# Edge preparation inside the gated-graph stage, four scatter lanes in staggered steps, and tile compares cut to the lower tiles

## The chip, the core and the metric

The kernel runs on one core of one Trainium2 chip. The metric is the device time of one execution in microseconds (us). TensorE (PE) does matrix multiplies and its weight loads (PEld), VectorE (DVE) and ScalarE (ACT) work element by element, GpSimd (POOL) issues indirect DMAs, and SyncE (SP) issues plain DMAs. ACT also issues plain DMAs from its own queue.

## The reference, cut to what matters

Four stages run one after the other on 3125 nodes of width 256 and 53125 edges, sorted by their destination `dst`. Only the first one is touched:

```
edge_index = jnp.stack([src, dst])
h = layernorm(x)
for i in range(5):                         # LAYERS
    m = h @ weight[i]
    msgs = m[src] * edge_attr[:, None]
    agg = jax.ops.segment_sum(msgs, dst, num_segments=n_nodes)
    h = gru_cell(agg, h, w_ih, w_hh, b_ih, b_hh)
x = x + h
```

A mixture of six experts, an attention over the same edges and a switch of eight experts follow; the change leaves their code as it is.

## The kernel before

**The dense matrix.** The weighted edges are written into a dense matrix `a_dram` in DRAM (3200 rows by source, 3352 columns by destination), so that `agg` becomes a matrix multiply. The matrix is zeroed in eight column stripes (`zero_row`, `ZERO_COLS`), and then POOL scatters the weights with 416 indirect DMAs of 128 single elements each.

**Groups and weights.** The edges lie in 416 tiles of 128 edges; four tiles (`ST`) form a group, and there are `VS` = 104 groups. Edges with the same source and destination must be added, so `weigh(v)` compares the address of each edge of a tile with those of all 512 edges of its group (one DVE instruction per tile, with an accumulator) and writes the summed weights to `wt`. It reads the 512 addresses and weights of its group from `said`, which SP loads with one broadcast DMA per group into three buffers. An edge whose destination is cut by a group's border goes to an extra "virtual" column, so that different groups never write the same element.

**Order of the scatters.** POOL takes the groups in batches of `SG` = 8. Within a batch it issues row r = 0 of all eight groups, then row 1, and so on to row 3. Group k of a batch has its own semaphore, `landed[k]`, and a scatter waits for the landing of the one before it in its group, which was issued eight scatters earlier, and for its own weights (`weighed`).

**Preparation.** `phase_edges` is a block of its own ahead of all that: it loads the edges, makes addresses, the `need` table (how many groups a chunk of columns needs), the picking matrix and what the attention stage needs. A barrier ends it, and `phase_gated_gnn` begins with loads of `x` and the weights.

**Layer 0.** Columns are worked in `NCH` = 7 chunks of 448. `load_chunk(c)` on ACT waits until the groups that chunk c needs have landed, and then issues five ring loads and one of the virtual columns; PE multiplies (`gather`, `virtual`, `merge`), and `gates` does the GRU. The order of the chunks and the gates in layer 0 is the hand-written table `FIRST_LAYER`; ACT and PE both follow it in order. ACT waits for `b_ready`, the sum of the gate biases, ahead of the first `load_chunk`; in DVE's program that sum stands behind the last `weigh`. Gates of layer 0 wait for all weights (`weighed` = 416), since their scratch memory is the same. The later layers load the ring from SP.

Of the kernel before, what the change touches and what calls it, by code (L numbers as in the profile page):

```python
# [23 lines left out]
P = 128  # L24
# [25 lines left out]
ST, SG = 4, 8  # L50
SE = ST * P
VS = ET // ST
VB = NP
# [3 lines left out]
BC = 3  # L57
ZS, ZG = SG, VS // SG - 1
# [24 lines left out]
def open_shared(nc, ctx, a):  # L83
# [19 lines left out]
    s.stats = s.sb("stats", [TP, NT, 6])  # L103
    s.mv = s.sb("mv", [TP, NT, 2])
    s.rstd = s.sb("rstd", [TP, NT])
# [14 lines left out]


def phase_edges(nc, s, a):

    with ExitStack() as ctx:
        def sb(name, shape, dt=F32):
            return ctx.enter_context(nc.sbuf_tensor(name, shape, dt))
        raw_i = sb("raw_i", [P, 3, EC, P], I32)
        raw_f = sb("raw_f", [P, 4, EC, P])
        dst_e = sb("dst_e", [P, EC * P])
        base_f = sb("base_f", [P, EC * P])  # L130
        lead = sb("lead", [P, P])
        corner = sb("corner", [P, EC + 1])
        quarter = sb("quarter", [P, EC + 1])
        off = sb("off", [P, EC, P])
        key = sb("key", [P, EC, P])
        ones = sb("ones", [P, P])
        below, below_all = sb("below", [P, NCH]), sb("below_all", [1, NCH])
        below_out = sb("below_out", [P, EC * P])
        steps = sb("steps", [1, NCH, P])
        need_f = sb("need_f", [1, NCH + ZG])  # L140
        type_i, type_f = sb("type_i", [NT, TP], I32), sb("type_f", [NT, TP])
        typ, skip = sb("typ", [TP, NT]), sb("skip", [TP, TYPES])
        first_i, last_i, last_f = sb("first_i", [VS, 1], I32), sb("last_i", [1, ZG], I32), sb("last_f", [1, ZG])
        first_f = sb("first_f", [VS, 1])
        types_in, types_v, types_p, skipped = s.sem("e_types_in"), s.sem("e_types_v"), s.sem("e_types_p"), s.sem("e_skipped")
        cleared, loaded, converted = s.sem("e_cleared"), s.sem("e_loaded"), s.sem("e_converted")
        made, turned, copied = s.sem("e_made"), s.sem("e_turned"), s.sem("e_copied")
        ends_in, keyed, counted, summed, needed = (s.sem("e_" + n) for n in ("ends_in", "keyed", "counted", "summed", "needed"))
        one_hot = s.sem("e_one_hot")
        full = ET - 1 - (EC - 1) * P  # L150
        rest = E - (ET - 1) * P
        block = ctx.enter_context(nc.Block())

        @block.sync
        def _(sp):
            sp.wait_ge(cleared, 4)
            n = 0
            for k, name in enumerate(("src", "dst", "edge_type_8", "edge_weight")):
                to = raw_f[:, 3] if k == 3 else raw_i[:, k]
                for c in range(EC):  # L160
                    rows = P if c < EC - 1 else full
                    at = c * P * P
                    sp.dma_start(to[0:rows, c, :], a[name][at:at + rows * P].rearrange("(i p) -> i p", p=P)).then_inc(loaded, 16)
                    n += 16
                sp.dma_start(to[full:full + 1, EC - 1, 0:rest], a[name][(ET - 1) * P:E].rearrange("(i p) -> i p", i=1)).then_inc(loaded, 16)
                n += 16
            sp.dma_start(first_i[0:VS - 1, :], a["dst"][0:(VS - 1) * SE].rearrange("(v e) -> v e", e=SE)[:, 0:1], allow_slow_non_contiguous=True).then_inc(ends_in, 16)
            sp.dma_start(first_i[VS - 1:VS, :], a["dst"][(VS - 1) * SE:(VS - 1) * SE + 1].rearrange("(v e) -> v e", e=1)).then_inc(ends_in, 16)
            for g in range(ZG):
                at = (g + 1) * ZS * SE - 1  # L170
                sp.dma_start(last_i[:, g:g + 1], a["dst"][at:at + 1].rearrange("(v e) -> v e", e=1)).then_inc(ends_in, 16)
            sp.dma_start(type_i[:, :], a["node_type_4"].rearrange("(t p) -> t p", p=TP)).then_inc(types_in, 16)
            sp.dma_start(skip[:, :], a["L1_gnn_skip"].rearrange("(o t) -> o t", o=1).broadcast_to([TP, TYPES])).then_inc(types_in, 16)
            sp.wait_ge(loaded, n)
            sp.wait_ge(keyed, 4)
            for k, held in ((0, key), (1, raw_f[:, 3])):
                for c in range(EC):
                    rows = P if c < EC - 1 else full + 1
                    at = c * P * P
                    sp.dma_start(s.kw_dram[k:k + 1, at:at + rows * P].rearrange("o (i p) -> (o i) p", p=P), held[0:rows, c, :]).then_inc(s.kw_out, 16)  # L180
            sp.wait_ge(types_in, 32)
            sp.wait_ge(ends_in, 16 * (ZG + 2))
            sp.wait_ge(s.kw_out, 16 * 2 * EC)

        @block.scalar
        def _(act):
            act.wait_ge(cleared, 7)
            for k in range(2):
                if k:
                    act.wait_ge(s.zeroed, 16)  # L190
                act.dma_start(s.a_zero[:, :, ZERO_COLS[k][0]:ZERO_COLS[k][1]],
                              s.zero_row[:, 0:ZERO_COLS[k][1] - ZERO_COLS[k][0]].unsqueeze(1).to_broadcast([P, AR // P, ZERO_COLS[k][1] - ZERO_COLS[k][0]])).then_inc(s.zeroed, 16)
            act.wait_ge(types_in, 32)
            act.activation(skip[:, :], skip[:, :], ACT.Sigmoid).then_inc(skipped, 1)

        @block.gpsimd
        def _(pool):
            pool.memset(s.ident[:, :], 0.0).then_inc(made, 1)
            pool.memset(s.first_row[:, :], 0.0).then_inc(made, 1)
            pool.iota(s.iota_row[:, :], pattern=[[1, P]], base=0, channel_multiplier=0,  # L200
                      allow_small_or_imprecise_dtypes=True).then_inc(made, 1)
            pool.memset(lead[:, :], 0.0).then_inc(made, 1)
            pool.memset(ones[:, :], 1.0).then_inc(made, 1)
            pool.iota(corner[:, :], pattern=[[0, EC + 1]], base=0, channel_multiplier=1,
                      allow_small_or_imprecise_dtypes=True).then_inc(made, 1)
            pool.iota(steps[:, :, :], pattern=[[0, NCH], [SG * SE, P]], base=0, channel_multiplier=0,
                      allow_small_or_imprecise_dtypes=True).then_inc(made, 1)
            pool.iota(s.pick[:, :], pattern=[[1, NP]], base=0, channel_multiplier=0,
                      allow_small_or_imprecise_dtypes=True).then_inc(made, 1)
            pool.wait_ge(made, 8)  # L210
            pool.affine_select(out=s.ident[:, :], in_=s.ident[:, :], compare_op=ALU.not_equal, fill=1.0, base=0,
                               pattern=[[-1, P]], channel_multiplier=1).then_inc(made, 1)
            pool.affine_select(out=s.first_row[:, :], in_=s.first_row[:, :], compare_op=ALU.not_equal, fill=1.0, base=0,
                               pattern=[[0, P]], channel_multiplier=1).then_inc(made, 1)
            pool.affine_select(out=lead[:, :], in_=lead[:, :], compare_op=ALU.not_equal, fill=1.0, base=0,
                               pattern=[[-ST, P // ST], [0, ST]], channel_multiplier=1).then_inc(made, 1)

        @block.vector
        def _(dve):
            for k, fill in ((0, 0), (1, PAD_DST), (2, 0)):  # L220
                dve.memset(raw_i[:, k, EC - 1, :], fill).then_inc(cleared, 1)
            dve.memset(raw_f[:, 3, EC - 1, :], 0.0).then_inc(cleared, 1)
            dve.memset(s.eps[:, :], EPS).then_inc(cleared, 1)
            dve.memset(s.zero[:, :], 0.0).then_inc(cleared, 1)
            dve.memset(s.zero_row[:, :], 0.0).then_inc(cleared, 1)
            dve.wait_ge(loaded, 16 * 4 * (EC + 1))
            dve.tensor_copy(raw_f[:, 0], raw_i[:, 0]).then_inc(converted, 1)
            dve.tensor_copy(raw_f[:, 1], raw_i[:, 1]).then_inc(converted, 1)
# [7 lines left out]
            for c in range(NCH):  # L236
                if c:
                    dve.wait_ge(counted, c)
# [64 lines left out]
        def _(pe):  # L303
# [9 lines left out]
            for k in (1, 2):  # L313
                for c in range(EC):
                    mm = pe.transpose(s.bank[k][:, c * P:(c + 1) * P], raw_f[:, k, c, :], s.ident[:, :])
# [1820 lines left out]
```

## Time and profile before

| | |
|---|---|
| median of 3 runs | 5350.44 us (5343.92 to 5350.65) |
| the profiled execution | 5347.77 us, of which 5346.0 us are the span from first to last instruction |
| edge preparation (`phase_edges`) | 0 to 47 us |
| weights (`weigh`) on DVE | 70 to 441 us |
| scatters on POOL | 71 to 694 us |
| layer 0 on PE | 447.9 to 1015.5 us |

Times within the span count from its first instruction. The profiled execution is 2.7 us under the median. Layers 1 to 4 of this stage and the three later stages fill the other 4330 us.

### The profile page before, as it was taken

What the parts mean: (1) busy time and instruction counts of PE and PEld (TensorE: products, weight loads), DVE (VectorE), ACT (ScalarE), POOL (GpSimd) and SP (SyncE); (2) the same over time, 40 slices, a digit from 0 to 9 for tenths busy, and PEclk for the clock granted to TensorE, in tenths of its full rate; (3) what the DMA queues carried; (4) which work ended last, traced back from release to release, by engine and by line L of the source; (5) the groups of instructions that cost most, each with busy time, mean ns of one, the idle gap of its engine ahead of it and who ended that gap; (6) DMA issues with size and microseconds to landing.
All of it is one profiled execution on the core that took longest, in us unless ns stands there. A gap on an engine that the chain in (4) does not pass through costs nothing. (4 is left out here: it accounts for less than half of the span.)

```text
span 5346.0 us, 49892 instructions
## 1 busy us (share of the span) xinstructions
PE 4214.2 (79%) x13506; PEld 2463.9 (46%) x13506; DVE 1890.7 (35%) x5276; ACT 753.7 (14%) x1800; POOL 1293.6 (24%) x1317
## 2 busy tenths in 40 slices
PE   2105888999999999999969979996778356768494
PEld 1003444555455455555547765543444145554363
DVE  4792001000101100101143343225666777776203
ACT  1000011000101100100023322222333100001221
POOL 1677710000000000000000000006777167771202
PEclk7557999999999999999979999998898667678697
DMA  8985322223232233222310011227777233331232
GB/s 295 245 193 159 107 53 88 85 101 109 78 103 87 85 105 109 87 86 102 104 50 0 0 33 53 77 76 222 238 241 242 76 92 102 103 103 55 72 114 69
DMA packets 418139, 588.29 MB, mean 110 GB/s; under 512 B 73832, under 2 KB 360498, under 8 KB 417904
## 3 DMA queue, kind: packets, MB, share of 16 engines
q1 hardware_dynamic: 281026, 387.66, 22.9%
q0 software_dynamic: 59648, 115.52, 7.3%
q10 hardware_dynamic: 77358, 83.73, 5.3%
q8 instruction: 61, 1.00, 0.1%
q14 instruction: 46, 0.38, 0.0%
HBM read 474.25 MB, written 112.76 MB: 110 GB/s over the span
## 5 line engine op out<-in xcount | busy, mean ns | idle before, releaser
L1264 POOL DMA_INDIRECT c_rows<-k_dram,c_idx x416 | 394.3, 948 | 3093.9 <-ACT c_idx L1304 2929.7
L731 PE MATMUL bank<-a_ring,hr 128*128 128x448 f32 (+1 forms) x2100 | 817.9, 551 | 340.7 <-DMA a_ring<-a_dram 337.8
L731 PEld LDWEIGHTS bank<-a_ring,hr 128*128 128x128 f32 (+1 forms) x2100 | 404.5, 194 | 748.3 <-issue 737.5
L655 DVE SCALAR_TENSOR_TENSOR g_scratch<-bank,b_hh,g_scratch 128x448 f32<-128x448 f32 x70 | 47.9, 684 | 1765.5 <-PE bank L756 1765.5
L731 PE MATMUL bank<-a_ring,x 128*128 128x448 f32 (+1 forms) x1400 | 533.6, 542 | 2.9 <-ACT x L588 2.9
L1614 PE MATMUL bank<-d_sel,d_msg 128*128 128x128 f32 x1664 | 368.4, 378 | 170.2 <-DVE d_msg L1580 167.3
L525 POOL DMA_INDIRECT a_dram<-wt,addr x416 | 423.4, 1018 | 263.2 <-DVE g_scratch L646 144.9
L1562 POOL DMA_INDIRECT d_rows<-v_dram,d_idx x416 | 404.5, 972 | 244.6 <-ACT d_idx L1571 132.5
L1614 PEld LDWEIGHTS bank<-d_sel,d_msg 128*128 128x128 f32 x1664 | 301.9, 265 | 236.8 <-issue 236.8
L731 PEld LDWEIGHTS bank<-a_ring,x 128*128 128x128 f32 (+1 forms) x1400 | 264.9, 190 | 267.4 <-issue 263.5
L756 PE MATMUL bank<-hT,w_hh 128*128 128x448 f32 x840 | 350.6, 540 | 2.9 <-DVE g_scratch L659 2.9
L1363 PE MATMUL bank<-q_win,c_selT 128*128 128x256 f32 x832 | 290.0, 433 | 0.0
L1199 PE MATMUL bank<-wqkv,x_tile 128*125 128x512 f32 (+1 forms) x800 | 266.6, 492 | 18.5 <-ACT x_tile L1154 14.5
L1352 PE MATMUL bank<-ident,c_sel 128*128 128x128 f32 x417 | 135.2, 324 | 139.2 <-ACT c_selT L1287 87.2
L1343 DVE TENSOR_TENSOR c_prod<-c_rows,bank 128x256 f32<-128x256 f32 x416 | 173.1, 416 | 179.6 <-PE bank L1363 101.1
L756 PEld LDWEIGHTS bank<-hT,w_hh 128*128 128x128 f32 x840 | 155.9, 190 | 144.4 <-issue 138.7
L761 PE MATMUL bank<-x,w_in 128*128 128x448 f32 x504 | 210.0, 539 | 0.0
L1199 PEld LDWEIGHTS bank<-wqkv,x_tile 128*125 128x125 f32 x800 | 149.1, 189 | 131.8 <-issue 121.8
L646 DVE SCALAR_TENSOR_TENSOR g_scratch<-said,addr_f 128x512 f32<-128x512 f32 x276 | 189.2, 745 | 44.4 <-DMA said<-kw_dram 43.5
L1580 DVE TENSOR_TENSOR d_msg<-d_rows,alpha 128x256 f32<-128x256 f32 x416 | 175.6, 422 | 73.7 <-DMA d_rows<-v_dram,d_idx 72.8
L1352 PEld LDWEIGHTS bank<-ident,c_sel 128*128 128x128 f32 x417 | 61.9, 148 | 290.1 <-issue 132.2
L1588 DVE TENSOR_TENSOR aggT<-aggT,bank 128x256 f32 x416 | 172.7, 415 | 34.2 <-PE bank L1614 30.6
(320 smaller groups left out, 4823.1 us busy)
## 6 DMA issues: line engine op xcount, KB each, us to landing
a_ring<-a_dram SPq DMA_DIRECT2D x140, 1120.0 KB
q_win<-q_dram SPq DMA_DIRECT2D x416, 128.0 KB
a_ring<-a_dram ACTq DMA_DIRECT2D x35, 1120.0 KB
said<-kw_dram SPq DMA_DIRECT2D x69, 512.0 KB, 5.3
a_dram<-zero_row SPq DMA_DIRECT2D x6, 5600.0 KB
v_dram<-v_tab ACTq DMA_DIRECT2D x26, 968.0 KB
k_dram<-tab SPq DMA_DIRECT2D x25, 1000.0 KB
g_scratch<-kw_dram SPq DMA_DIRECT2D x35, 512.0 KB, 5.0
```

The lines of the kernel that those rows point to most:

```text
L525: pool.indirect_dma_start(out=s.a_flat, out_offset=bass.IndirectOffsetOnAxis(ap=s.addr[:, i:i + 1], axis=0), in_=wt[:, i:i + 1], in_offset ...
L646: dve.scalar_tensor_tensor(out=junk[:, i % 2, :], in0=said[v % BC][:, 0, :], scalar=s.addr_f[:, i:i + 1], in1=said[v % BC][:, 1, :], op0=A ...
L731: mm = pe.matmul(agg_bank[n % 2][f][:, 0:CH], hr[l % 2][0:m, t, f * P:(f + 1) * P], ring[0:m, (n * KGS + g) % AG, t % KG, :], start=(t == ...
L756: mm = pe.matmul(gate_bank[g % 3][:, 0:CH], w_hh[:, f, part * P:(part + 1) * P], hT[:, f, now], start=(f == 0), stop=(stop and f == FH - 1))
L761: mm = pe.matmul(gate_bank[g % 3][:, 0:CH], w_in[:, l, f, part * P:(part + 1) * P], agg_of(l, c, f), start=(start and f == 0), stop=(f == ...
L1199: i = pe.matmul(s.bank[2 * (y % 2) + part][0:TP, 0:hi - lo], x_tile[:, k, f, :], w[:, f, y, lo:hi], start=(f == 0), stop=(f == FH - 1))
L1264: pool.indirect_dma_start(out=rows[:, k, :], out_offset=None, in_=k_dram, in_offset=bass.IndirectOffsetOnAxis(ap=idx[:, k:k + 1], axis=0)) ...
L1352: pe.transpose(s.bank[k % 2][:, 0:P], sel[:, k % PSR, :], s.ident[:, :]).then_inc(turned, 1)
L1363: pe.matmul(s.bank[2 + k % PSR][:, 0:D], selT[:, k % PSR, :], q_win[:, k % QR, :], start=True, stop=True).then_inc(q_done, 1)
L1562: pool.indirect_dma_start(out=rows[:, k, :], out_offset=None, in_=v_dram, in_offset=bass.IndirectOffsetOnAxis(ap=idx[:, k:k + 1], axis=0)) ...
L1580: dve.tensor_tensor(msg[:, k % PSR, :].rearrange("p (h d) -> p h d", h=HEADS), rows[:, k, :].rearrange("p (h d) -> p h d", h=HEADS), alpha ...
L1614: mm = pe.matmul(s.bank[k % PSR][:, f * P:(f + 1) * P], msg[:, k % PSR, f * P:(f + 1) * P], sel[:, k % PSR, :], start=True, stop=True)
```

## The change

It has five parts. (1) `phase_edges` is gone as a block; its instructions stand inside `phase_gated_gnn`, the part that addresses need (`locate`) ahead of the first `weigh`, the rest between the weighs of groups 11 to 16 (`beside`), and its scratch lies in the memory of `s.hr1`. The twelve single loads of `last_i` become one strided load, and the edge loads are three per array. (2) `weigh` compares tile j of a group with tiles 0 to j only, so its four instructions read 128, 256, 384 and 512 columns instead of 512 each; a later tile's scatter overwrites with the full sum. (3) The bias sum is made after group 10. (4) The scatters go in 107 steps: a step issues row 0 of group `step`, row 1 of the group before, row 2 and row 3 of the ones before that, on `SG` = 4 lanes. (5) SP issues the zero stripes 2 to 7 at groups 4, 14, ..., 54 instead of 1, 3, ..., 11, and chunk 3 and chunk 4 stand one place later in `FIRST_LAYER`. The barrier between the two blocks goes away.

```diff
-ST, SG = 4, 8
+ST, SG = 4, 4
+LAG = 1
...
-FIRST_LAYER = (("agg", 0), ("agg", 1), ("agg", 2), ("agg", 3), ("gates", 0), ("agg", 4), ("gates", 1), ("rows", 0), ("gates", 2), ("rows", 1),
+FIRST_LAYER = (("agg", 0), ("agg", 1), ("agg", 2), ("gates", 0), ("agg", 3), ("gates", 1), ("rows", 0), ("agg", 4), ("gates", 2), ("rows", 1),
                ("agg", 5), ("gates", 3), ("rows", 2), ("gates", 4), ("rows", 3), ("agg", 6), ("gates", 5), ("rows", 4), ("gates", 6), ("rows", 5))
...
         @block.sync
         def _(sp):
+            sp.wait_ge(cleared_raw, 4)
+            load_edges(sp, "dst", raw_i[1], nodes_in)
+            load_edges(sp, "src", raw_i[0], nodes_in)
             sp.dma_start(hr[0][:, 0:NT - 1, :], a["x"][0:(NT - 1) * P, :].rearrange("(t p) f -> p t f", p=P)).then_inc(x_in, 16)
...
+            sp.wait_ge(keyed, 1)
+            store_words(sp, 0, key)
+            sp.wait_ge(kw_out, 16 * 4)
             for v in range(VS):
                 if v >= BC:
                     sp.wait_ge(weighed, (v - BC + 1) * ST)
                 sp.dma_start(said[v % BC][:, :, :], s.kw_dram[:, v * SE:(v + 1) * SE].rearrange("(o k) n -> o k n", o=1).broadcast_to([P, 2, SE])).then_inc(said_in[v % BC], 16)
-                if v % 2 == 1 and 2 + v // 2 < len(ZERO_COLS):
+                if v % 10 == 4 and 2 + v // 10 < len(ZERO_COLS):
+                    zero_columns(sp, 2 + v // 10)
...
         @block.gpsimd
         def _(pool):
-            for b in range(VS // SG):
...
-                for r in range(ST):
-                    for k in range(SG):
-                        v = b * SG + k
-                        i = v * ST + r
-                        if b or r:
-                            pool.wait_ge(landed[k], 16 * (b * ST + r))
-                        pool.wait_ge(weighed, i + 1)
-                        pool.indirect_dma_start(out=s.a_flat, out_offset=bass.IndirectOffsetOnAxis(ap=s.addr[:, i:i + 1], axis=0),
-                                                in_=wt[:, i:i + 1], in_offset=None).then_inc(landed[k], 16)
+            for step in range(VS + LAG * (ST - 1)):
+                if step < VS:
+                    if step % SG == 0:
+                        b = step // SG
...
+                    pool.wait_ge(weighed, (step + 1) * ST)
+                for r in range(ST):
+                    v = step - LAG * r
+                    if 0 <= v < VS:
+                        i = v * ST + r
+                        if v >= SG or r:
+                            pool.wait_ge(landed[v % SG], 16 * (v // SG * ST + r))
+                        pool.indirect_dma_start(out=s.a_flat, out_offset=bass.IndirectOffsetOnAxis(ap=addr[:, i:i + 1], axis=0),
+                                                in_=wt[:, i:i + 1], in_offset=None).then_inc(landed[v % SG], 16)
...
             def weigh(v):
...
-                    dve.scalar_tensor_tensor(out=junk[:, i % 2, :], in0=said[v % BC][:, 0, :], scalar=s.addr_f[:, i:i + 1], in1=said[v % BC][:, 1, :],
+                    n = (i - v * ST + 1) * P
+                    dve.scalar_tensor_tensor(out=junk[:, i % 2, 0:n], in0=said[v % BC][:, 0, 0:n], scalar=addr_f[:, i:i + 1], in1=said[v % BC][:, 1, 0:n],
...
+            locate()
             dve.wait_ge(x_in, 32)
+            beside = {10: add_biases, 11: count_below, 12: name_relations, 13: bound_chunks, 14: pick_first, 15: by_edge, 16: windows}
             for v in range(VS):
                 weigh(v)
                 if v < 2 * GT:
                     (measure if v % 2 == 0 else scale)(v // 2)
-            dve.wait_ge(w_loaded, 16 * (LAYERS + 4))
-            dve.tensor_tensor(b_sum[:, :], b_ih[:, :], b_hh[:, :], ALU.add).then_inc(b_ready, 1)
+                elif v in beside:
+                    beside[v]()
```

On POOL, in the middle of the scatters before the change, each scatter waits for its weights and for one of eight semaphores in turn (`g_landed0` to `g_landed7`; a row is one instruction, and each signals the semaphore that it waits for):

```order
L525 DMA a_dram<-wt,addr 10726400x1 [waits g_weighed,g_landed2]
L525 DMA a_dram<-wt,addr 10726400x1 [waits g_weighed,g_landed3]
L525 DMA a_dram<-wt,addr 10726400x1 [waits g_weighed,g_landed4]
L525 DMA a_dram<-wt,addr 10726400x1 [waits g_weighed,g_landed5]
L525 DMA a_dram<-wt,addr 10726400x1 [waits g_weighed,g_landed6]
L525 DMA a_dram<-wt,addr 10726400x1 [waits g_weighed,g_landed7]
L525 DMA a_dram<-wt,addr 10726400x1 [waits g_weighed,g_landed0]
L525 DMA a_dram<-wt,addr 10726400x1 [waits g_weighed,g_landed1]
```

The semaphore of a scatter here last rose eight rows earlier. On POOL after the change, two steps of four scatters, with the table load that opens every fourth step between them (`need` says which zero stripes must be there):

```order
L405 DMA a_dram<-wt,addr 10726400x1 [waits g_landed3,g_weighed]
L405 DMA a_dram<-wt,addr 10726400x1 [waits g_landed2]
L405 DMA a_dram<-wt,addr 10726400x1 [waits g_landed1]
L405 DMA a_dram<-wt,addr 10726400x1 [waits g_landed0]
L395 TENSOR_LOAD need
L395 ISA x2
L405 DMA a_dram<-wt,addr 10726400x1 [waits e_zeroed,g_landed0,g_weighed]
L405 DMA a_dram<-wt,addr 10726400x1 [waits g_landed3]
L405 DMA a_dram<-wt,addr 10726400x1 [waits g_landed2]
L405 DMA a_dram<-wt,addr 10726400x1 [waits g_landed1]
```

The first scatter of a step (the row with `e_zeroed`) now waits for `g_landed0`, the semaphore of the scatter directly ahead of it; the three behind it wait for the semaphores of scatters that were issued four earlier. On ACT before the change, the rows around the first `load_chunk` (`b_ready` is the bias sum):

```order
L545 COPY hT<-bank 128x2x53 [waits g_norm_t]
L548 TENSOR_LOAD need [waits g_b_ready]
L548 ISA x2
L477 DMA a_ring<-a_dram 128x5x448 [waits g_landed5,g_landed4,g_landed6,g_landed3,g_landed7,g_landed2,g_side_mm,g_landed1,g_landed0]
L477 DMA a_ring<-a_dram 128x5x448 [waits g_side_mm] x2
```

And after it:

```order
L425 COPY hT<-bank 128x2x53 [waits g_norm_t]
L415 ACT_TABLE_LOAD
L493 ACTIVATE skip<-skip 125x4 [waits e_types_in]
L428 TENSOR_LOAD need [waits e_edges_done,g_b_ready]
L428 ISA x2
L312 DMA a_ring<-a_dram 128x5x448 [waits g_landed3,g_landed2,g_side_mm,g_landed1,g_landed0]
L312 DMA a_ring<-a_dram 128x5x448 [waits g_side_mm] x2
```

The wait for the bias sum stays where it was, with a wait for the rest of the preparation beside it; what has moved is the place on DVE where both are raised, from behind group 103 to behind groups 10 and 16.

## Rows read from the trace of the kernel before

**Rows 1.** The page: span, and POOL and TensorE in 40 slices of 134 us.

```profile
span 5346.0 us, 49892 instructions
...
PE   2105888999999999999969979996778356768494
...
POOL 1677710000000000000000000006777167771202
```

**Rows 2.** Timeline of TensorE: start us, busy us, instructions, idle time before and its releaser.

```profile
447.85 40.90 PE L731 MATMUL bank<-a_ring,hr 128*128 128x448 f32 x100 [288.89 <-DMA a_ring<-a_dram]
...
819.40 39.45 PE L731 MATMUL bank<-a_ring,hr 128*128 128x448 f32 x100 [6.19 <-DMA a_ring<-a_dram]
...
1015.52 31.84 PE L731 MATMUL bank<-a_ring,x 128*128 128x448 f32 x84 [0.74 <-ACT x L588]
```

**Rows 3.** Timeline of ACT and its DMA queue (ACTq): last work ahead of the chunks, first and sixth chunk.

```profile
158.14 1.36 ACT L545 COPY hT<-bank 128x256 f32<-128x256 f32 x5
442.21 24.20 ACTq L477 DMA_DIRECT2D a_ring<-a_dram  x5
...
814.11 22.41 ACTq L477 DMA_DIRECT2D a_ring<-a_dram  x5
```

**Rows 4.** Timeline of DVE: 128-column compares, first and last weigh instruction, the bias sum.

```profile
30.68 1.14 DVE L251 SCALAR_TENSOR_TENSOR off<-raw_f,corner,off 128x128 f32<-128x128 f32 x4
...
69.98 0.75 DVE L646 SCALAR_TENSOR_TENSOR g_scratch<-g_scratch,addr_f 128x512 f32<-128x512 f32 x1 [17.52 <-DMA g_scratch<-kw_dram]
...
440.25 0.74 DVE L646 SCALAR_TENSOR_TENSOR g_scratch<-said,addr_f 128x512 f32<-128x512 f32 x1
...
440.92 0.16 DVE L687 TENSOR_TENSOR b_sum<-b_ih,b_hh 128x6 f32<-128x6 f32 x1
```

**Rows 5.** Timeline of SP's queue: first load of x, two zero stripes.

```profile
47.09 0.39 SPq L486 DMA_DIRECT2D hr<-in_x_dram  x1
...
104.73 0.55 SPq L502 DMA_DIRECT2D a_dram<-zero_row  x1
...
125.38 0.55 SPq L502 DMA_DIRECT2D a_dram<-zero_row  x1
```

**Rows 6.** Timeline of POOL: scatters after a wait, back to back, and in a quiet stretch.

```profile
133.76 1.22 POOL L525 DMA_INDIRECT a_dram<-wt,addr  x1 [3.43 <-DVE g_scratch L646]
135.29 1.04 POOL L525 DMA_INDIRECT a_dram<-wt,addr  x1 [0.30 <-issue]
...
198.87 1.39 POOL L525 DMA_INDIRECT a_dram<-wt,addr  x1 [1.30 <-DVE g_scratch L646]
200.57 1.06 POOL L525 DMA_INDIRECT a_dram<-wt,addr  x1 [0.30 <-issue]
...
482.56 0.96 POOL L525 DMA_INDIRECT a_dram<-wt,addr  x1 [0.30 <-issue]
```

**Rows 7.** Scatters by tile, 470 to 500 us: issue to landing.

```profile
DMA to landing us min/median/max: 2.1/2.1/2.2
```

**Rows 8.** The same, 200 to 300 us.

```profile
DMA to landing us min/median/max: 3.6/4.7/6.4
```

**Rows 9.** The same, 130 to 175 us.

```profile
DMA to landing us min/median/max: 6.6/7.7/10.0
```

**Rows 10.** The same, 560 to 570 us.

```profile
DMA to landing us min/median/max: 5.1/5.7/6.0
```

**Rows 11.** Stretches: length, busy (x) of PE, PEld, DVE, ACT, POOL; clock, DMA share, GB/s.

```profile
504.00:512.00 8.00, 3.69 (x6) 1.86 (x7) 0.00 (x0) 0.00 (x0) 6.16 (x7) 0.57 1.02 360
130.00:175.00 45.00, 15.26 (x44) 9.02 (x44) 22.09 (x76) 6.75 (x20) 31.20 (x30) 0.65 0.99 331
200.00:300.00 100.00, 0.00 (x0) 0.00 (x0) 98.53 (x291) 0.00 (x0) 77.76 (x74) 0.50 0.86 190
```

**Rows 12.** DMA issues, 200 to 300 us: the group loads of `weigh`.

```profile
said<-kw_dram SPq DMA_DIRECT2D x24, 512.0 KB, 5.3
g_scratch<-kw_dram SPq DMA_DIRECT2D x13, 512.0 KB, 4.9
```

More of the change, by code:

```diff
@@ L554, in load_chunk @@
                     act.wait_ge(v_mm, c)
[L555 removed]
+                whole = act.value_load(need[0:1, NCH + ZG + c:NCH + ZG + c + 1], min_val=SG, max_val=VS)
                 act.wait_ge(virt_clear, 1)
@@ L599, in _ @@
                     copy_norm(t)
+            act.wait_ge(types_in, 32)
+            act.activation(skip[:, :], skip[:, :], ACT.Sigmoid).then_inc(skipped, 1)
             act.wait_ge(b_ready, 1)
+            act.wait_ge(edges_done, 1)
             for what, c in FIRST_LAYER:
@@ new lines, in count_below, with name_relations @@
+            def count_below():
+                for c in range(NCH):
+                    if c:
+                        dve.wait_ge(counted, c)
+                    dve.tensor_scalar(below_out, raw_f[1].rearrange("i c p -> i (c p)"), float((c + 1) * CH), 0.0, ALU.is_lt, ALU.add,
+                                      accum_out=below[:, c:c + 1]).then_inc(counted, 1)
+            def name_relations():
+                dve.tensor_copy(s.dst_by_tile[:, :, :], raw_i[1]).then_inc(converted, 1)
+                dve.wait_ge(kinds_in, 16 * 3)
+                dve.scalar_tensor_tensor(out=raw_f[2], in0=raw_i[2], scalar=float(NR), in1=raw_f[0], op0=ALU.mult, op1=ALU.add).then_inc(converted, 1)
@@ L800, in turns @@
                 return [lambda: turn(l, c, 0), lambda: turn(l, c, 1)]
+            pe.wait_ge(made, 3)
+            pe.wait_ge(converted, 4)
+            pe.matmul(s.bank[7][:, 0:EC + 1], lead, corner[:, :], start=True, stop=True).then_inc(led, 1)
+            pe.wait_ge(made, 11)
+            pe.wait_ge(keyed, 1)
+            for c in range(EC):
+                n = min(P, ET - c * P)
+                mm = pe.transpose(s.bank[6][:, c * P:c * P + n], key[0:n, c, :], s.ident[0:n, 0:n])
+            mm.then_inc(key_t, 1)
             for g in range(NT // GT):
@@ L805, in _ @@
                     turn_norm(t)
+            pe.wait_ge(counted, NCH)
+            pe.matmul(s.bank[7][:, 0:NCH], ones, below[:, :], start=True, stop=True).then_inc(summed, 1)
+            pe.wait_ge(converted, 6)
+            pe.wait_ge(addressed, 2)
+            for c in range(EC):
+                mm = pe.transpose(s.bank[6][:, c * P:(c + 1) * P], raw_f[2][:, c, :], s.ident[:, :])
+            mm.then_inc(kind_t, 1)
+            pe.wait_ge(needed, 1)
+            for c in range(EC):
+                mm = pe.transpose(s.bank[7][:, c * P:(c + 1) * P], raw_f[1][:, c, :], s.ident[:, :])
+            mm.then_inc(sorted_t, 1)
+            pe.wait_ge(sorted_out, 1)
+            pe.matmul(s.bank[7][:, :], s.first_row[:, :], dst_e, start=True, stop=True).then_inc(based, 1)
+            pe.wait_ge(sorted_out, 2)
+            pe.wait_ge(type_v, 1)
+            pe.transpose(s.bank[6][0:TP, 0:NT], type_f, s.ident[0:NT, 0:NT]).then_inc(type_t, 1)
             pe.wait_ge(norm_left, NT)
-            pe.wait_ge(cleared, 2)
+            pe.wait_ge(edges_done, 1)
+            pe.wait_ge(picked, 1)
+            pe.wait_ge(cleared, 4)
             pe.wait_ge(side_left, 4 * LAYERS)
```

403 lines of the change are left out of this document (179 added, 224 removed).

## The prediction

> **What bounds the kernel now.** I read the page first, then TensorE's and ACT's timelines, then the producers of what they wait for. On the page [rows 1] TensorE is nearly idle for its first three slices and then busy to slice 20; POOL works in slices 1 to 4 of 134 us. The reader should see that about 450 us pass before the matrix work starts. TensorE's timeline says what it stood for: the first chunk's multiply starts at 447.85 us after 288.89 us of waiting for a ring load, the sixth chunk's at 819.40, and layer 1 at 1015.52 [rows 2]. From 447.85 on layer 0 is a chain of TensorE's own work with short waits for ring loads.
>
> ACT issues those loads. It finished its last earlier work at 158.14 + 1.36 us and issued the first load at 442.21 [rows 3], just behind the bias sum, which DVE did at 440.92 + 0.16, after the last weigh instruction [rows 4]. The scatters of the first chunk had landed long before (16 of 104 groups). So the head of the program is bounded by DVE's 416 compares, through a tiny sum that stands behind them. The scatters themselves end at about 694 us, earlier than TensorE comes to the later chunks, and nothing waits for them.
>
> **What the change takes away.** With the sum behind group 10, layer 0 may start as soon as the first chunk's groups have landed. From then on TensorE can no longer be late by its start: seven chunks of work (about 570 us) start some 200 us earlier, and the bound passes to whoever delivers the groups. That is POOL, and its order changes too. So the whole question is how fast a step of four scatters goes.
>
> **One step.** The program order shows that a step's first scatter waits for the landing of the one issued just before. The three others wait for scatters issued four earlier, which have landed by then. A step therefore takes: release of the first scatter, four issues, and one whole landing. In the trace before, a scatter that had waited takes 1.22 us (1.39 beside a busy DVE), its successor starts 0.30 later, and back-to-back scatters follow at 1.26 us in a quiet stretch (0.96 + 0.30) and 1.34 beside DVE (1.04 + 0.30) [rows 6]. I add 0.27 us and 0.09 us from release to start for the two kinds, an estimate that makes both end 1.48 to 1.49 us after the release; the bounds are 0 and 0.5.
>
> The landing is what decides, and the trace has it in four surroundings, counted from the start of the issue: 2.1 us with no other traffic [rows 7], 4.7 (3.6 to 6.4) while the groups' `said` loads run [rows 8], 7.7 (6.6 to 10.0) while a zero stripe is written [rows 9], 5.7 (5.1 to 6.0) during ring loads [rows 10]. So a step takes
> quiet: 0.27 + 1.22 + 0.30 + 2 x 1.26 + 2.1 = 6.4 us;
> beside `said`: 0.09 + 1.39 + 0.30 + 2 x 1.34 + 5.2 = 9.7 us;
> beside a zero stripe: 4.5 + 7.3 = 11.8 us.
> I take 5.2 and not 4.7 for `said`, since the loads will now fill the DMA engines (below), and 7.3 for the stripes, between the lowest and the median, since fewer scatters are in flight. Before, four scatters took 4 x 1.26 to 4 x 1.34, 5.0 to 5.4 us, in any surroundings. POOL gets slower, by a fifth to a factor of two.
>
> The Trainium skill (DMA: Bandwidth & Descriptors, "Anatomy of one DMA — SWDGE (gpsimd) path") gives a DMA a fixed cost of about 2.0 us that scales with nothing. The quiet rows agree (2.1), the others do not. By that rule a step would cost 6.4 us all the time, which is the first rival.
>
> **When the first step starts.** Before, 23.6 us lie between the first load of `x` (47.09) and the end of the first weigh instruction [rows 4, 5]. Now that load is issued behind six edge loads, at about 6 us, and shares the DMA engines with 8.3 MB of zeros (2.7 and 5.6 MB) and with the store of the addresses, which must land before `said` is read. Half of the 8.3 MB at the 331 GB/s of the stretch with stripes [rows 11] is 13 us, the store's round trip about 5. I take 48 us, bounds 40 and 58. Before, the first scatter went at 71.
>
> **When the weighs end.** A full compare takes 0.67 us start to start (440.25 to 440.92), one of 128 columns 0.28 [rows 4]. With 128, 256, 384 and 512 columns a group's four take about 1.9 us instead of 2.7. But the loads can't keep up: in 200 to 300 us, 37 group loads [rows 12] kept the DMA engines 0.86 busy [rows 11], 2.3 us each. So a group costs 2.4 us, 250 us for 104. A zero stripe and two group loads took 20.6 us before (104.73 to 125.38 [rows 5]), so a stripe alone takes some 16; less the little that overlaps, six cost 92. The first chunk's ring loads add 20 (five of 1.1 MB and 1.3 MB of virtual columns, at the 360 GB/s of a stretch of ring loads [rows 11]), normalisation and the moved preparation some 8 that no load covers. 48 + 92 + 250 + 20 + 8 = 418 us, bounds 400 and 440. Before, it was 441. The rest of the preparation is hidden behind the loads; without that cover its DVE time is 15 to 20 us more.
>
> **How far POOL has come by then.** 92 us of stripes give 92 / 11.8 = 7.8 steps, the other 278 us give 278 / 9.7 = 28.7, and 0.8 is saved because the first three steps are shorter: 37.3 steps of 107 at 418 us. Chunk c needs its groups in fours: 16, 32, 48, 60, 76, 92 and 104, and the last of a group's scatters goes three steps after its first. So chunk 5 is ready after step 95, 57.7 quiet steps later: 57.7 x 6.4 = 370 us. The ring loads of chunks 2, 3 and 4 fall into that time; each lasts some 20 us and lengthens two or three steps by 3.6 to 3.0 us, 8 us a chunk, 24 in all. 418 + 370 + 24 = 812 us.
>
> **Where it meets the old chain.** In the order of layer 0, behind chunk 5 stand gates 3, gates 4, chunk 6, gates 5 and gates 6, as before; from the load of chunk 5 (814.11) to layer 1 (1015.52) are 201 us of TensorE's work [rows 2, 3]. Chunk 6 is ready 12 steps, some 77 us, after chunk 5, ahead of the 100 us that TensorE needs until it wants it. So the time moves by when chunk 5's load is issued: 812 against 814.11, -2 us. All behind that is the same. 5347.8 - 2 = 5346 by the profiled execution, 5348 by the median of three; I put 5352, since the landing beside saturated loads has more room above than below. **The 300 us that the early start could give are eaten by a scatter order that waits a whole landing per step.**
>
> **Rivals.** (a) Landing costs 2.1 us throughout. Then chunk 5 is ready at 48 + 95 x 6.4 - 8 = 648 us, and the time is 814 - 648 = 166 us lower, 5182. For it: the quiet rows. Against it: 74 scatters beside `said` had a median of 4.7. Chance 0.03.
>
> (b) Landing with few in flight is somewhat faster than in the stream of eight (towards the 3.6 of rows 8). With 3.9, a step beside `said` is 8.4 us: 278 / 8.4 = 33.1 steps, 4.4 more, 28 us earlier: 5320. It is faster by more than 0.2% from a landing of about 4.6 down. Chance 0.24.
>
> (c) Slower: the landing beside a DMA system that is now always full is like that beside the stripes. With 7.3, 278 / 11.8 = 23.6 steps, 5.1 fewer, 33 us later: 5384. It decides from a landing of about 5.8 up, which rows 8 and 10 both reach. Chance 0.34.
>
> (d) POOL doesn't matter, since something else holds layer 0's start: the rest of the preparation (`edges_done`) or the first gates, which need all weights. Two chunks and four gates take 196 us (819.40 to 1015.52 [rows 2]), a gate phase some 19 of it, so chunks 3 to 6 and all seven gates take 2 x 196 - 19 = 373. From 418 that ends at 791, 224 us earlier: 5123. Against it: chunk 5 can't be ready by then at any landing seen in rows 8. Chance 0.01.
>
> **How the numbers follow.** About no change: 0.38, the likeliest single case, from the sum. The bounds move the sum so: first step +-9, weigh end +-6, landing beside `said` +-20 (1.1 us x 28.7 steps x 6.4 / 9.7), stripes -3 to +12, quiet step +-0.15 us x 57.7 = +-9, ring bursts +-8; together about +-27 as a root of squares, and 8 in 10 are held by -34 to +41 about the median before: 5316 to 5391. A measurement of this kernel tells a change from none at about 0.2%, 10.7 us. Faster 0.28 (a, b and d), same 0.38, slower 0.34.
>
> **What would show it.** The trace after should have POOL's scatters in fours with a gap of 1 to 1.2 us ahead of each four while nothing else moves, and some 4 us beside loads; the last weigh at 400 to 440; the first chunk's multiply near 240; TensorE waiting ahead of chunks 1 to 5 for scatters; chunk 5's load at 780 to 850, and layer 1 201 us after it. Wrong would be: scatters without such gaps, a landing under 4 us or over 6 beside `said`, or a chain in which chunk 5 isn't awaited.

## The result, and the profile after

The changed kernel takes 5379.08 us (median of 4 runs, 5374.30 to 5388.94) against 5348.24 us before (4 runs, 5343.92 to 5350.65): the ratio is 1.0061, 95% interval 1.0044 to 1.0078. It is slower by 0.6%, 31 us.

The page of the changed kernel, its span and TensorE and POOL in 40 slices of 134 us (compare [rows 1]):

```profile
span 5372.6 us, 49587 instructions
...
PE   3034866999999999999979988996777357778494
...
POOL 2345554000000000000000000005777257771202
```

POOL used to be 0.6 to 0.7 busy in its slices and done in the sixth; now it is 0.3 to 0.5 busy and works through seven. TensorE's matrix work starts a slice earlier, but it is stretched over the same slices as POOL's. The span has grown by 26.6 us.

TensorE's timeline after: start us, busy us, idle time before and its releaser. First, second and sixth chunk, and the first multiplies of layer 1 (compare [rows 2]):

```profile
261.79 39.56 PE L728 MATMUL bank<-a_ring,hr 128*128 128x448 f32 x100 [131.08 <-DMA a_ring<-a_dram]
...
417.28 40.34 PE L728 MATMUL bank<-a_ring,hr 128*128 128x448 f32 x100 [97.03 <-DMA a_ring<-a_dram]
...
849.07 39.47 PE L728 MATMUL bank<-a_ring,hr 128*128 128x448 f32 x100 [42.61 <-DMA a_ring<-a_dram]
...
1045.25 5.15 PE L728 MATMUL bank<-a_ring,x 128*128 128x448 f32 x13 [0.74 <-ACT x L468]
```

The first multiply comes 186 us earlier than before, and layer 1 comes 29.7 us later. All that was gained at the front is given back between: every chunk but the last now waits 17 to 131 us for its ring load (the last waits 6). ACT's DMA queue after, first and sixth chunk (compare [rows 3]):

```profile
250.92 28.10 ACTq L312 DMA_DIRECT2D a_ring<-a_dram  x5
...
843.69 22.51 ACTq L312 DMA_DIRECT2D a_ring<-a_dram  x5
```

From the load of chunk 5 to layer 1 are 1045.25 - 843.69 = 201.6 us, as before (201). So the whole difference is the date of this load: 843.69 against 814.11, +29.6 us. What it waited for stands on POOL. POOL's timeline after: the first scatter, the last step while loads run, a quiet stretch, and the scatter whose landing lets chunk 5's load go (compare [rows 6]):

```profile
58.42 1.15 POOL L405 DMA_INDIRECT a_dram<-wt,addr  x1 [52.41 <-DVE g_scratch L644]
...
408.67 1.20 POOL L405 DMA_INDIRECT a_dram<-wt,addr  x1 [5.16 <-DVE g_scratch L644]
410.17 1.17 POOL L405 DMA_INDIRECT a_dram<-wt,addr  x1 [0.30 <-issue]
...
412.90 0.96 POOL L405 DMA_INDIRECT a_dram<-wt,addr  x1 [0.30 <-issue]
419.20 0.96 POOL L405 DMA_INDIRECT a_dram<-wt,addr  x1 [5.34 <-DVE g_scratch L644]
...
447.37 0.95 POOL L405 DMA_INDIRECT a_dram<-wt,addr  x1 [0.30 <-issue]
450.27 0.95 POOL L405 DMA_INDIRECT a_dram<-wt,addr  x1 [1.95 <-DMA a_dram<-wt,addr]
451.53 0.96 POOL L405 DMA_INDIRECT a_dram<-wt,addr  x1 [0.30 <-issue]
...
841.38 0.96 POOL L405 DMA_INDIRECT a_dram<-wt,addr  x1 [0.30 <-issue]
```

The reader should see fours: one gap ahead of each four, of 3.6 to 5.4 us between 300 and 420 us while group loads run (two of them shown) and of 1.9 us when nothing else moves, and 0.30 us within a four. Where a gap is put down to DVE, the weighs in question had been done for long (POOL is at its 37th four at 419.20, when DVE does the last group), so it is the landing of the scatter ahead. The scatter at 841.38 lands 2.1 us later, at 843.5, and the load goes at 843.69.

The waits of the changed kernel up to layer 1: engine, tile and line, releaser; total us, times, longest:

```profile
PE bank L728 <- DMA a_ring<-a_dram: 392.3, 7, 131.1
...
POOL a_dram L405 <- DMA a_dram<-wt,addr: 247.6, 79, 8.5
POOL a_dram L405 <- DVE g_scratch L644: 153.1, 23, 52.4
```

Without the 52.4 us ahead of the first scatter, POOL stood 348 us waiting for landings. Stretches after: length, busy (x count) of PE, PEld, DVE, ACT and POOL, clock, DMA share, GB/s (compare [rows 11]):

```profile
60.00:260.00 200.00, 33.49 (x115) 19.91 (x113) 116.09 (x474) 15.77 (x42) 75.90 (x73) 0.57 0.87 266
260.00:420.00 160.00, 57.66 (x158) 31.46 (x159) 107.36 (x440) 1.34 (x3) 66.09 (x65) 0.66 0.87 266
430.00:500.00 70.00, 40.53 (x127) 22.43 (x126) 0.00 (x0) 1.34 (x3) 37.81 (x40) 0.81 0.18 47
```

From 260 to 420 us, 65 scatters are 16.25 steps, 9.85 us each; from 430 to 500 us the 40 scatters make ten steps of 7.0, a ring load's end among them, and undisturbed ones take 6.67 (from one gap to the next). DVE's first and last weigh instructions (compare [rows 4]) and SP's queue at the start: the store of the addresses, the first group's load, two zero stripes (compare [rows 5]):

```profile
48.50 0.35 DVE L644 SCALAR_TENSOR_TENSOR g_scratch<-g_scratch,addr_f 128x128 f32<-128x128 f32 x1 [32.00 <-DMA g_scratch<-kw_dram]
...
419.20 0.75 DVE L644 SCALAR_TENSOR_TENSOR g_scratch<-said,addr_f 128x512 f32<-128x512 f32 x1
```

```profile
28.73 0.99 SPq L328 DMA_DIRECT2D kw_dram<-x  x1
...
40.86 0.37 SPq L357 DMA_DIRECT2D g_scratch<-kw_dram  x1
...
57.47 0.66 SPq L335 DMA_DIRECT2D a_dram<-zero_row  x1
...
102.20 0.55 SPq L335 DMA_DIRECT2D a_dram<-zero_row  x1
```

### The profile page after: what moved, and what is told of

Same layout as the page of the kernel before. It is cut to its first block and busy times, and to the rows that moved or that the text cites. A ratio compares the mean times of both kernels' runs of the same rounds, so it can differ in the third digit from the quotient of the medians.

```text
span 5372.6 us, 49587 instructions
## 1 busy us (share of the span) xinstructions
PE 4231.7 (79%) x13506; PEld 2482.1 (46%) x13506; DVE 1810.4 (34%) x5276; ACT 751.5 (14%) x1799; POOL 1278.9 (24%) x1317
## 5 line engine op out<-in xcount | busy, mean ns | idle before, releaser
L405 POOL DMA_INDIRECT a_dram<-wt,addr x416 | 409.3, 984 | 504.2 <-DMA a_dram<-wt,addr 247.6
L1638 PE MATMUL bank<-d_sel,d_msg 128*128 128x128 f32 x1664 | 392.9, 398 | 145.9 <-DVE d_msg L1604 141.7
L1638 PEld LDWEIGHTS bank<-d_sel,d_msg 128*128 128x128 f32 x1664 | 323.8, 283 | 215.0 <-issue 214.9
L1370 DVE TENSOR_REDUCE score<-c_prod 128x256 f32 x416 | 175.2, 421 | 0.1
```

The lines of the kernel that those rows point to most:

```text
L405: pool.indirect_dma_start(out=s.a_flat, out_offset=bass.IndirectOffsetOnAxis(ap=addr[:, i:i + 1], axis=0), in_=wt[:, i:i + 1], in_offset=N ...
L1370: dve.tensor_reduce(score[:, :, bass.ds(i, 1)].rearrange("p h o -> p (h o)"), prod[:, k % 2, :].rearrange("p (h d) -> p h d", h=HEADS), AX ...
L1638: mm = pe.matmul(s.bank[k % PSR][:, f * P:(f + 1) * P], msg[:, k % PSR, f * P:(f + 1) * P], sel[:, k % PSR, :], start=True, stop=True)
```

## The experiments

My theory is that of the prediction: in the new order a step waits one whole landing, because its first scatter needs the semaphore of the scatter directly ahead of it, and the early start only moves the wait from the head to between the chunks. The main rivals are that the staggering itself is at fault, that the group loads alone hold POOL, and that another of the five parts costs the time. Ratios are against the kernel before, run on the same chip; its medians there lie between 5348 and 5357 us, so the difference of two times from different chips carries up to 9 us.

**1. The same lanes, another order within a step.** The newest group's scatter goes last. Then the nearest landing that a scatter waits for is that of one issued three scatters earlier, not one.

```diff
-                for r in range(ST):
+                for r in reversed(range(ST)):
```

> The changed kernel with one thing turned round: within a step the rows go 3, 2, 1, 0 instead of 0, 1, 2, 3. Lanes, groups under way, waits and all other parts stay. The shortest distance between a scatter and the one whose landing it waits for grows from one issue to three. Theory (a step waits for a whole landing): a step costs landing plus release plus one issue, or four issues, whichever is longer: about 5.0 us when quiet (was 6.67), 7.2 beside the group loads (was 9.6), 9.3 beside a zero stripe (was 11.8); chunk 5's load near 685 us instead of 843.7, the kernel near 5220 us. Rival (four lanes under full DMA engines, or the other parts of the change, cost the time): within 15 us of 5379.

Measured: 5243.92 us, ratio 0.9788 (0.9772 to 0.9805), layer 1 at 915.4 us. POOL in a quiet stretch, and its waits up to layer 1:

```profile
513.98 0.96 POOL L405 DMA_INDIRECT a_dram<-wt,addr  x1 [0.30 <-issue]
515.25 0.96 POOL L405 DMA_INDIRECT a_dram<-wt,addr  x1 [0.30 <-issue]
516.51 0.96 POOL L405 DMA_INDIRECT a_dram<-wt,addr  x1 [0.30 <-issue]
517.77 0.96 POOL L405 DMA_INDIRECT a_dram<-wt,addr  x1 [0.30 <-issue]
```

```profile
POOL a_dram L405 <- DMA a_dram<-wt,addr: 150.2, 84, 6.5
...
POOL a_dram L405 <- DVE g_scratch L644: 61.1, 29, 6.8
```

The gap in quiet stretches is gone (a step takes 5.05 us), and the waits for landings fall from 348 to 211 us. One word in the order of a loop is worth 135 us. Beside loads a landing is longer than three scatters, so a wait is left there: 8.3 us a step in the mean of the 45 steps from 56.6 to 431.4 us, and 7.6 from 309.6 to 416.2 us, where no stripe is written and 7.2 was expected. The kernel took 24 us more than expected.

**2. Eight lanes.** Now the nearest landing that is awaited is that of the scatter five earlier.

```diff
-ST, SG = 4, 4
+ST, SG = 4, 8
```

> The changed kernel with SG = 8 instead of 4: eight lanes, so that a step's first scatter waits for one issued 17 scatters earlier, and the second row for one five earlier. Chunk thresholds go by eights again. Theory: a step is four issues, 5.0 to 5.4 us, nearly everywhere (6.7 beside a stripe); chunk 5 is ready near 607 us, about when TensorE wants it (weights done at 420 plus gates and chunks 3 and 4, some 180 us, is 600); the kernel near 5145 us. Rival (the staggered order itself or the folded preparation costs the time): 5340 to 5380.

Measured: 5182.07 us, ratio 0.9679 (0.9663 to 0.9695). Landings between 300 and 400 us, minimum, median and maximum; then POOL's waits, and TensorE at the first gates:

```profile
DMA to landing us min/median/max: 3.8/5.3/7.1
```

```profile
POOL a_dram L405 <- DVE g_scratch L644: 57.8, 23, 51.1
POOL a_dram L405 <- DMA a_dram<-wt,addr: 49.5, 45, 5.0
```

```profile
453.29 3.36 PE L753 MATMUL bank<-hT,w_hh 128*128 128x448 f32 x4 [19.34 <-ACT g_scratch L457]
```

The waits for landings are down to 49.5 + 57.8 - 51.1 (the first scatter) = 56 us. The four lanes alone cost 5379 - 5182 = 197 us. It is 37 us slower than I expected, and most of that stands behind the last row: the gates wait for all weights, and the last weigh now ends at 452.5 us, 32 us later than in the changed kernel. What made the weighs later is argued at the end and not shown by a run of its own.

**3. The old batches under the rest of the change** (eight lanes, row 0 of eight groups, then row 1, and so on), to tell the staggering from the lanes.

```diff
-            for step in range(VS + LAG * (ST - 1)):
...
+            for b in range(VS // SG):
...
                 for r in range(ST):
-                    v = step - LAG * r
...
+                    for k in range(SG):
+                        v = b * SG + k
```

> The changed kernel with the scatter loop of before: batches of eight groups, row by row, eight lanes. All other parts of the change stay. Theory: the same as with eight staggered lanes, near 5140 us, since both are bound by the issue and then by TensorE from the last weight on. Rival (the other parts of the change cost the 30 us): 5370 or more, and so clearly over before.

Measured: 5185.80 us, ratio 0.9687 (0.9671 to 0.9704). It equals eight staggered lanes. So with eight lanes staggering neither helps nor harms; what both have and the changed kernel lacks is the distance between an issue and the landing it awaits. The expected time was 46 us too low, for the most part by the same late weighs (the last starts at 452.2 us).

**4. The kernel before, with the bias sum after group 10 and nothing else.**

```diff
+                elif v == 2 * GT:
+                    dve.wait_ge(w_loaded, 16 * (LAYERS + 4))
+                    dve.tensor_tensor(b_sum[:, :], b_ih[:, :], b_hh[:, :], ALU.add).then_inc(b_ready, 1)
...
-            dve.wait_ge(w_loaded, 16 * (LAYERS + 4))
-            dve.tensor_tensor(b_sum[:, :], b_ih[:, :], b_hh[:, :], ALU.add).then_inc(b_ready, 1)
```

> The kernel before with one edit: the sum of the gate biases is made behind group 10 instead of behind the last weigh. Theory: layer 0 starts near 205 us instead of 448; chunk 3 needs 64 groups, which land near 460; gates 0 end near 540, chunk 5's load goes at about 640 instead of 814, the kernel near 5175 us. Rival (the start of layer 0 is held by something else, or the time comes back later): 5340 to 5350.

Measured: 5225.70 us, ratio 0.9756 (0.9740 to 0.9772). One moved line gives 131 us: what the prediction read as the bound of the kernel before was the bound. It gives 51 us less than expected, again largely through the weighs, of which the last starts at 475.1 us instead of 440.3. The preparation folded in, the shorter compares, the moved stripes and the table together are then worth 5226 - 5186 = 40 us (against experiment 3).

**5. The changed kernel with only the first three group loads**, to tell the landing beside loads from the landing itself. It leaves out the other 101 loads, so its results are not the program's, and only its times are used.

```diff
-                sp.dma_start(said[v % BC][:, :, :], ...
+                if v < BC:
+                    sp.dma_start(said[v % BC][:, :, :], ...
...
-                dve.wait_ge(said_in[v % BC], 16 * (v // BC + 1))
+                dve.wait_ge(said_in[v % BC], 16)
```

> The changed kernel with the group loads of weigh taken away but for the first three (the compares read what those left, so the sums of later groups are not those of their edges, and the scatters write other values to the same places). Waits, lanes and stripes stay. Theory (the landing is slow where other traffic fills the DMA engines): steps away from the stripes fall from 9.6 to some 6.7 us at once, stripes keep them near 11.8 until about 175 us; the last weigh is done near 290 us, chunk 5's load goes near 770 us instead of 843.7, the kernel some 75 us under the changed one. Rival (a scatter's landing is slow early for a reason of its own, as which rows it hits or the busy DVE): chunk 5's load moves by less than 20 us.

Measured: 5298.89 us, ratio 0.9899 (0.9883 to 0.9916), chunk 5's load at 763.62. POOL between two steps while DVE still weighs:

```profile
228.85 0.97 POOL L406 DMA_INDIRECT a_dram<-wt,addr  x1 [0.30 <-issue]
231.76 1.16 POOL L406 DMA_INDIRECT a_dram<-wt,addr  x1 [1.94 <-DVE g_scratch L645]
```

The gap beside a busy DVE but without group loads is 1.9 us, the quiet one. So it was the loads that made a step 10 us and not DVE's work. The 80 us that the kernel gains are not the scatters' landings alone: SP, no longer held back by the loads, also issues the six zero stripes between 55 and 182 us instead of 57 and 270. Yet with three loads left four lanes are still 117 us behind eight lanes that have them all: the order, not the loads, is the larger part.

**6. Full compares of 512 columns in the changed kernel**, for the claim that the loads hide what the shorter compares save.

```diff
-                    n = (i - v * ST + 1) * P
+                    n = SE
```

> The changed kernel with all four compares of a group on 512 columns again. Theory (in this form the group loads and the scatters' landings set the pace, not the compares): a group's compares take 2.7 us against the 2.3 us of its load, so the last weigh comes 15 to 30 us later than 420; chunk 5's load moves by 10 us or less, the kernel by less than 12 us. Rival (the cut compares carry the change): 80 us slower, 0.8 us for each of 104 groups.

Measured: 5401.86 us, ratio 1.0090 (1.0073 to 1.0107), chunk 5's load at 866.35. The theory missed. The last compare starts at 457.75 instead of 419.20 us, so the stretch in which a step costs 10 us instead of 6.7 lasts 38 us longer. POOL's timeline places the 23 us by which chunk 5's load is later: its 37th four starts at 433.5 us instead of 419.2, its 40th at 464.4 instead of 443.6, and from there on the distance grows by only 2 us. So 14 us were lost by the 37th four, in steps that had become dearer (10.5 us instead of 10.0 in the mean), and 6 in the next three, which still ran beside loads. Part of the 14 is spread between executions: in experiment 7, whose program is the same up to there but for the compares, the 37th four starts at 426.7 us. Against that run chunk 5's load is 19 us later. The shorter compares do count.

**7 and 8. The old order of chunks and gates**, with four and with eight lanes.

```diff
-FIRST_LAYER = (("agg", 0), ("agg", 1), ("agg", 2), ("gates", 0), ("agg", 3), ("gates", 1), ...
+FIRST_LAYER = (("agg", 0), ("agg", 1), ("agg", 2), ("agg", 3), ("gates", 0), ("agg", 4), ...
```

> The changed kernel with the order of layer 0 of before (chunk 3 ahead of gates 0, chunk 4 ahead of gates 1). Theory (chunk 5's groups set the time): chunks 3 and 4 wait for the same scatters; the gates that now come after them still end ahead of chunk 5's groups, so chunk 5's load stays within 5 us of 843.7 and the time does too. Rival (the new order of layer 0 costs the 30 us): 5350.

Measured: 5383.96 us, ratio 1.0063 (1.0046 to 1.0080), as the changed kernel; chunk 5's load goes at 847.79.

> Eight lanes and the order of layer 0 of before together. With eight lanes the last weigh (447 us) and TensorE's work behind it set the time, and chunk 3's groups land near 430. Theory: chunk 3 is worked from about 430 on, while the gates still wait for weights, and 10 to 20 us of TensorE's work leave the path: chunk 5's load near 615 instead of 628, the kernel 10 to 20 us under eight lanes alone. Rival (chunk 5's groups, ready near 620, take over at once): within 5 us of eight lanes alone.

Measured: 5184.10 us, ratio 0.9681 (0.9665 to 0.9698), as eight lanes with the new order. The table moves nothing in either, and my theory of a gain with eight lanes fell: chunk 3's load went only at 447.88 us, not near 430, five us ahead of the last weigh (452.5).

**9. Eight lanes with only the first three group loads**, to see what still holds the fastest version (the edits of experiments 2 and 5 together).

> Eight lanes, and of the group loads only the first three are made, so that the sums aren't those of the later groups' edges. With eight lanes TensorE has had only 36 us of waits for ring loads from 440 us to layer 1, and 19 us ahead of the first gates, which waited for the last weigh at 447 us. Theory: what is left in the eight-lane version is the last weigh (19 us) and the scatters of the third chunk, which the group loads slow (its load comes at 359 us; at 5.3 us a step it would come near 331). Without the loads the last weigh ends before 300 us, and layer 1 starts some 47 us earlier, a time near 5135. Rival: from the first chunk on TensorE's own work alone sets the end, and the time stays within 10 us of 5182.

Measured: 5115.10 us, ratio 0.9557 (0.9541 to 0.9573). TensorE at chunk 2 and at layer 1:

```profile
337.62 39.59 PE L729 MATMUL bank<-a_ring,hr 128*128 128x448 f32 x100 [26.77 <-DMA a_ring<-a_dram]
...
779.38 10.79 PE L729 MATMUL bank<-a_ring,x 128*128 128x448 f32 x28 [0.74 <-ACT x L469]
```

Layer 1 starts 63 us earlier than with all loads (842.6), more than the expected 47. The rival, TensorE's work alone, is out: the group loads and the weighs behind them still cost the eight-lane version 67 us. Without the loads the step from four lanes to eight is worth 5299 - 5115 = 184 us, nearly the 197 with them.

**10. Eight lanes, newest last** (the edits of experiments 1 and 2 together).

> Eight lanes, and within a step the rows in the order 3, 2, 1, 0. Theory: with eight lanes no scatter has to wait for a landing of importance any more, so a further relief of the order moves nothing: within 10 us of the eight-lane version's 5182. Rival: landings beside loads (5 to 7 us) still hold back eight lanes, whose oldest landing is some 5 us old when it is awaited; then the loads of chunks 1 and 2 (270 and 359 us) come 10 us or more earlier, and the time falls by as much, to about 5170.

Measured: 5266.07 us, ratio 0.9838 (0.9822 to 0.9855): 84 us slower than eight lanes in the forward order. Neither the theory nor the rival had that. In the reversed order row 1 of a group stands at the third place of a step and the row 0 that it awaits at the fourth place of the step before, three scatters earlier, however many lanes there are; in the forward order it is five. So the reversal that rescued four lanes (one to three) harms eight (five to three). That it is even slower than experiment 1, with the same distance, is seen at chunk 5. POOL and ACT's queue of experiment 1, then of this one:

```profile
708.86 0.96 POOL L405 DMA_INDIRECT a_dram<-wt,addr  x1 [0.31 <-issue]
711.15 24.62 ACTq L312 DMA_DIRECT2D a_ring<-a_dram  x5
```

```profile
721.70 0.96 POOL L405 DMA_INDIRECT a_dram<-wt,addr  x1 [0.31 <-issue]
724.03 23.96 ACTq L312 DMA_DIRECT2D a_ring<-a_dram  x5
```

Both loads go 2.3 us after the start of a scatter; but with eight lanes a chunk's need is counted in eights, 96 groups instead of 92 for chunk 5, so four steps more must pass, 21 us. POOL had been 8 us ahead of experiment 1 at the same step, so 13 us are left at chunk 5 and at layer 1, and the two profiled executions are 14 us apart; the other 8 us between the medians I have not located.

The smallest distance back to an awaited landing orders the versions that differ from the changed kernel in lanes and order of the scatters alone, up to five, where the last weigh and TensorE's work take over:

| version | scatters back | time, us | layer 1 starts, us |
|---|---|---|---|
| changed kernel | 1 | 5379 | 1045 |
| 4 lanes, newest last | 3 | 5244 | 915 |
| 8 lanes, newest last | 3 | 5266 | 928 |
| 8 lanes | 5 | 5182 | 843 |
| batches of eight | 8 | 5186 | 848 |

It is the smallest distance and not the mean: over the four rows of a group the distances are 1, 5, 5, 5 in the changed kernel and 7, 3, 3, 3 in experiment 1, a mean of four in both, and 17, 5, 5, 5 and 23, 3, 3, 3 with eight lanes, a mean of eight in both.

Eight lanes in the order of the change, an edit of one number, beat both kernels by over 3%.

## Why the prediction came out as it did

The change was predicted to move nothing much, with 5352 us in 5316 to 5391; it came out at 5379, inside that, but slower by more than a measurement is uncertain. So its likeliest single case (no change, 0.38) didn't come, and the slower one (0.34) did. The mechanism was right; its sum was 812 us for chunk 5's load, which came at 843.7, and nearly all that was off in its terms lay on the same side. By its steps:

- **What bounded the kernel before.** Right: experiment 4 moves the sum alone and gains 131 us.
- **The first step**, 48 (40 to 58), came at 58.4, at the far end. The first weigh was done at 50.5, near my value; POOL then waited for the first zero stripes, whose landing I had not put ahead of it: SP, which waits for the same stripe, issues the next at 57.47, and in experiment 1, with the same start, POOL's wait of 50.6 us is put down to `a_dram<-zero_row`.
- **The end of the weighs**, 418, was 420. Six stripes, 104 loads, the ring bursts and the start came out right in their sum, though the start was 2.5 us later; the terms weren't measured one by one.
- **A step beside loads**, 9.7 beside `said` and 11.8 beside stripes, was 10.0 in the mean over the 36 steps from 58.4 to 419.2, against 9.9 in the prediction's mix; the ten steps from 303.4 to 398.3 us, beside group loads alone, took 9.5 each. By 418 us I had 37.3 steps; it was 36, mostly because of the start: 1.3 steps, 9 us.
- **The quiet step**, 6.4, was 6.67, and this is the largest mis-sized term: 0.27 x 57.7 = 16 us. I took the time from a landing to the end of the first issue as 1.49 us, from scatters that had waited for DVE. After a landing POOL starts 2.90 - 2.1 = 0.8 us late and then issues in 0.96: 1.75 us.
- **The ring bursts** of chunks 2, 3 and 4, 24 us, were 26: what their steps take beyond 6.67 us adds up to 10, 7 and 9. Another 4 us fell to the end of chunk 1's ring load, issued at 408.08, which the sum has nowhere: it counts the first chunk's load before the last weigh and those of chunks 2 to 4 after it.
- Together 1 (weighs) + 9 + 16 + 2 + 4 = 32 us, and the load came 31.7 later. **Behind chunk 5** all was the same: 201.6 us to layer 1 against 201.
- **The rivals.** (a), 2.1 us throughout, and (b), 3.9 beside loads, are out: 9.85 us a step in 260 to 420 us, where (a) needs 6.4 and (b) 8.4. (c) was priced near the outcome, but its mechanism didn't happen: beside `said` a step took 9.5 us and not 11.8. The slower end came from sizes in the likeliest case, so the chance put on slower was put there for another reason than the one that came. (d) is out for four lanes; with eight lanes its bound, the last weigh and TensorE's work after it, is what holds.
- **What would show it.** The gaps ahead of fours, the waits at chunks 1 to 5 (97, 58, 17, 40 and 43 us) and chunk 5's load came as described. The first multiply was to come near 240 and came at 262: sixteen groups need 19 steps, which at 10 us end at 58 + 190 = 248, and the load goes at 250.9. The gap in quiet was 1.9 us, where I had put 1 to 1.2; the sum's own terms (2.1 + 0.27 - 0.96) make it 1.4.

One wording in it, and in the text on the change, was inexact: the three other scatters of a step wait for one with four scatters between, thus five back, as the table above counts.

## What to carry to other kernels

In a chain of DMAs that wait for each other, count how many issues lie between one and the landing that it awaits, over every wrap of the lanes: issues in between must cover the longest landing of that stretch, here 5 to 7 us beside loads, thus about five issues of 1.26 us (with five, 56 us of such waits were left of 348). The smallest distance decides, not the mean, and both the number of lanes and the order within a step set it. And when a head is unblocked, price the next supplier at its new speed before counting the gain; here one part of the change was worth 131 us by itself, and another cost 197.

## What was not expected of the hardware

POOL needed about 0.8 us from a landing to the start of the scatter that waited for it, and the issue then took 0.96 us; after a wait for DVE the issue itself took 1.2 to 1.4 us [rows 6]. An issue's duration alone thus doesn't show what a restart costs.

The landing of a scatter of 128 single elements was 2.1 us in quiet to within 0.1 us, and 3.8 to 7.1 us (median 5.3) beside group and ring loads in experiment 2. The Trainium skill (DMA: Bandwidth & Descriptors, "Anatomy of one DMA — SWDGE (gpsimd) path") gives about 2.0 us that scale with nothing; the quiet rows agree, the others don't, and here the difference is 3.3 us on a step beside loads.

Traffic seems to act back: where POOL and the ring loads were faster in the first 450 us, the group loads ended later. The last weigh moved from 420 us (changed kernel) to 434 (experiment 1) and 452 (2 and 3), and with full compares from 441 (before) to 475 (4). The ring loads that went ahead of it fit: one chunk and the start of another in the changed kernel, two in experiment 1, three in 2, 3 and 4, and none in the kernel before. But no run takes those loads away alone, so the cause is argued and not shown. Three of my four expectations in the first series were too low by 37 to 51 us, for the most part by these late weighs.
